# Differential attention: scores and logits on two 64-row tiles of the TensorE array, pair copies on ScalarE, one pass over sixteen sequences

## The chip, the cores and the metric

The kernel runs on 1 core of a Trainium2 chip. The metric is the time of one whole execution on the device, in microseconds (us). It computes four layers one after another; only one stage of it, the differential attention of the second layer, is changed.

## The reference, cut to what matters

For each of 16 sequences of 512 tokens the stage takes q, k and v of 16 heads. A head has two halves (c = 0, 1) of 8 numbers for q and k, and 16 numbers for v:

```python
s_c  = q_c @ k_c.T * HD ** -0.5            # 512 x 512 for each half
a    = softmax(s_0) - lam * softmax(s_1)   # lam: one number from four small vectors
o    = a @ v                               # 512 x 16 for each head
o    = o * rsqrt(mean(o ** 2) + EPS) * w_sub * (1 - LAMBDA_INIT)
out  = concat(o) @ w_proj + b_proj         # 512 x 256
```

The softmax takes its maximum over each row of s_c. q and k are held as three bf16 parts each, and a score is the sum of six products of parts (`PRODUCTS`), laid along the contraction: 6 x 8 = 48 rows (`KROWS`).

## The kernel before, in words

`phase_c1b` holds the changed stage. `phase_c1a` ahead of it writes the parts of q and k (`qk_parts`) and v (`v1`) to memory; `phase_c2` after it reads its result `s1`.

The stage has a block of its own ahead of the loop: `load_once` brings in the small weights and waits for them (L1064), then VectorE clears all of `ks` (L1086), ScalarE and VectorE write the constant rows of `ks` (L1106), and lambda is worked out. After it comes a loop over 2 passes of `RUN` = 8 sequences; every pass is a block, so it drains and clears its semaphores.

Within a pass all engines walk through the same list of steps, written out by hand. A step s belongs to a head and a block of 128 rows of a sequence; 64 steps (`UNITS`) are a sequence. The kinds of work are:

- Score tiles (L1239): 128 queries x 512 keys of one half, contraction 96 rows (`SROWS`): the 48 rows of the half asked for and 48 rows of zeros in `ks`, which stand where the other half's queries are. Two a step. Each fills one of three PSUM banks that are taken in turn; VectorE reads it once for its row maximum (L1348) and frees the bank. The bank for a tile is waited for as `tile_read` of the third tile before it.
- Every 16 steps (`GSTEPS`, four heads) the maxima are split into three bf16 parts on VectorE (`split_max`, L1372, at step 15 of each 16), transposed (a "maxima" tile, L1245, step 1 of the next 16), copied (L1354) and sent by two DMAs of ScalarE's queue (L1317) into rows 96 to 101 of `qs`, so that the logits come out of TensorE with the maximum already subtracted.
- Logits (L1274), `LAG` = 23 steps behind the scores: for a unit u two matmuls with 102 rows, keys along the partitions, into one of two slots of two banks. ScalarE takes the exponential of both banks at once (L1325) into `pT`.
- Every second step a mix (L1290): four fp32 matmuls with 32 columns each, into one bank (`ps[..., 6]`), which sum v times the exponentials; ScalarE copies the bank out every 8 steps (L1331, `ao`).
- Every 8 steps a "pair" tile: four transposes of `ao` (L1251) into a bank of the ring of three, and a copy into `ot` by VectorE (L1359).
- Once a sequence the finish: reciprocals (L1391), six GpSimd operations (L1414 on), a sum, a root on ScalarE and a reciprocal (L1397 to L1401), two "oT" tiles (L1256, L1363), two "proj" tiles (L1261, L1367), and a store.

TensorE's order in a step sets how these meet:

```python
for t in tiles(s)[:1]:     # the first score tile
    tile(*t)
if 0 <= u < units:
    logits(u)
for t in tiles(s)[1:]:     # the second score tile, then maxima, pair, oT, proj
    tile(*t)
if u >= 4 and (u - 4) % 2 == 0 and (u - 4) // 2 < units // 2:
    mix((u - 4) // 2)
```

SyncE's queue gathers the rows of q and k for a sequence: 24 DMAs of 128 KB (L1216), from the moment that the exponentials of the sequence before the last are done, then v (L1219), then the store of an earlier one (L1202).

Of the kernel before, what the change touches and what calls it, by code (L numbers as in the profile page):

```python
# [6 lines left out]
F32 = mybir.dt.float32  # L7
BF16 = mybir.dt.bfloat16
# [4 lines left out]
P = 128  # L13
# [867 lines left out]
SROWS = 2 * KROWS  # L881
AROWS = SROWS + 2 * SPLIT
# [5 lines left out]
RING = 6  # L888
SLOTS_C1, LAG_C1 = 4, 3
RUN = 8  # L890
# [163 lines left out]
def phase_c1b(nc, c, d, count=B):  # L1054

    with ExitStack() as ctx:
# [18 lines left out]
        own = ph.sb("own", [P, 2], BF16)  # L1075

        qs = ph.sb("qs", [AROWS, 2, HEADS, S], BF16)
        ks = ph.sb("ks", [AROWS, 2, 2, HEADS, S], BF16)
        v1 = ph.sb("v1", [P, 2, Q, HEADS, 32])

        summed = None
        with nc.Block() as block:
            @block.vector
            def _(dve):
                nonlocal summed
                V(nc.vector.memset(ks[0:SROWS, :, :, :, :].bitcast(F32), 0.0))  # L1086
                V(nc.vector.memset(v1[:, :, :, :, HV:], 0.0))
                V(nc.vector.tensor_copy(identb[:, :], ident[:, :]))
                V(nc.vector.tensor_scalar(w_sub[:, :], w_sub[:, :], 1.0 - LAMBDA_INIT, None, ALU.mult))
                link(dve, V, nc.vector.tensor_tensor(lp[:, :, :], lams[:, 0:4:2, :], lams[:, 1:4:2, :], ALU.mult))  # L1090
                V(nc.vector.memset(v1[:, :, :, :, HV:HV + 1], 1.0))
                summed = link(dve, V, nc.vector.tensor_reduce(le[:, :], lp[:, :, :], AX.X, ALU.add))


            @block.gpsimd
            def _(pool):
                link(pool, G, nc.gpsimd.memset(own[SROWS:AROWS, :], 1.0))
                for half, base, mult in ((0, SPLIT - 1, -1), (1, -SPLIT, 1)):
                    cell = own[SROWS:AROWS, half:half + 1]
                    link(pool, G, nc.gpsimd.affine_select(out=cell, in_=cell, compare_op=ALU.is_ge, fill=0.0, base=base,  # L1100
                                                          pattern=[[0, 1]], channel_multiplier=mult))

            def own_rows(engine, copy, done, slot):
                engine.wait_ge(G.sem, 3)
                for half in range(2):
                    done(copy(ks[SROWS:AROWS, slot, half, :, :],  # L1106
                              own[SROWS:AROWS, half:half + 1].unsqueeze(2).broadcast_to([AROWS - SROWS, HEADS, S])))

            @block.vector
            def _(dve):  # L1110
                own_rows(dve, nc.vector.tensor_copy, V, 0)

            @block.scalar
            def _(act):
                own_rows(act, nc.scalar.copy, A, 1)

            @block.scalar
            def _(act):
                act.wait_ge(V.sem, summed)
                A(nc.scalar.activation(le[:, :], le[:, :], ACT.Exp))  # L1120

            @block.vector
            def _(dve):
                dve.wait_ge(A.sem, 3)
                V(nc.vector.scalar_tensor_tensor(lam[:, :], le[:, 0:1], LAMBDA_INIT, le[:, 1:2], ALU.add, ALU.subtract))
        ph.clear()

        vin = ph.sb("vin", [P, Q, DM])
        mx = ph.sb("mx", [P, 2, Q, 2, GH])
# [3 lines left out]
        pT = ph.sb("pT", [P, RING, 2, S])  # L1133
        ao = ph.sb("ao", [P, 2, S])
# [23 lines left out]
        PAIR_AT = 14  # L1158
        SQUARES, OT_AT, PROJ_AT = 6, 11, 14
        last_pair = [LAG + PAIR_AT + 8 * (8 * n + 7) for n in range(run)]  # L1160
        steps = last_pair[-1] + PROJ_AT + 1

        def pair_at(s):

# [1549 lines left out]
```

## Time and profile before

| | |
|---|---|
| median of 3 runs (lowest to highest) | 7320.98 us (7307.09 to 7324.34) |
| span of the profiled execution | 7317.2 us |
| PE busy, DVE busy, ACT busy over the span | 82%, 54%, 36% |
| mean granted TensorE clock | 0.903 of full |
| the stage: first DMA, first score, last score, last store issued | 1854.46, 1945.6, 3901.4, 3959.7 us |
| score tiles, exponentials in the stage | 2048, 1024 |

The profile has no own time for the profiled execution beside its span; the span lies within the spread of the runs, 3.8 us under their median. PE, DVE, ACT, POOL and SP are TensorE, VectorE, ScalarE, GpSimd and SyncE; PEld is TensorE's weight load. The granted clock is a share of 2.4 GHz, with 0.50 for 1.2 GHz.

### The profile page before, as it was taken

To read this page: it belongs to the slowest core of one execution; us is meant where nothing else is said; L and a number is where in the kernel's file an instruction comes from. 1 tells how busy PE (TensorE), PEld (TensorE's weight loads), DVE (VectorE), ACT (ScalarE), POOL (GpSimd) and SP (SyncE) were. 2 spreads that over 40 slices of the span, in tenths; PEclk is the share of its full clock that TensorE was granted. 3 is DMA by queue.
4 is the path that set the end of the run, shared out by engine and by line. 5 is a ranking of instruction groups with operands and counts; after the bars stand their busy time and mean duration, and the time that the engine had idled before them with its cause. 6 is when DMAs were issued, how large, how long until landed. Compare 5 with 4: busy or idle time off the path is not lost. (4 is left out here: it accounts for less than half of the span.)

```text
span 7317.2 us, 72365 instructions
## 1 busy us (share of the span) xinstructions
PE 5997.7 (82%) x24900; PEld 3140.3 (43%) x24900; DVE 3961.0 (54%) x8373; ACT 2629.7 (36%) x3435; POOL 1035.5 (14%) x721
## 2 busy tenths in 40 slices
PE   5876887777498988689897989599979978698998
PEld 3544453234133322123332444356545644355667
DVE  5776774134488886588884323255535547422221
ACT  3443442134265655356564323233223314111100
POOL 2232332025001011010101111000000000211112
PEclk8888888989699999799998999799989989899999
DMA  0000003666414230332321111100000003222245
GB/s 22 18 14 13 19 19 102 201 199 201 66 25 47 26 46 7 42 44 29 47 25 45 66 58 64 36 12 12 15 9 18 12 18 121 82 80 75 81 118 138
DMA packets 368448, 415.40 MB, mean 57 GB/s; under 512 B 25120, under 2 KB 342305, under 8 KB 367905
## 3 DMA queue, kind: packets, MB, share of 16 engines
q1 hardware_dynamic: 360032, 392.58, 22.0%
q0 software_dynamic: 6144, 16.79, 0.8%
q8 instruction: 194, 3.18, 0.2%
q10 hardware_dynamic: 1920, 1.57, 0.1%
q14 instruction: 158, 1.29, 0.1%
HBM read 289.75 MB, written 119.54 MB: 56 GB/s over the span
## 5 line engine op out<-in xcount | busy, mean ns | idle before, releaser
L1348 DVE TENSOR_REDUCE c1b_mx<-c1b_psum 128x1 f32<-128x512 f32 x2048 | 1294.4, 685 | 349.9 <-PE c1b_psum L1239 347.9
L1325 ACT ACTIVATE c1b_pT<-c1b_psum 128x1024 f32<-128x1024 f32 x1024 | 991.9, 1023 | 601.9 <-PE c1b_psum L1274 535.2
L1239 PE MATMUL c1b_psum<-c1b_ks,c1b_qs 96*128 96x512 bf16 x2048 | 744.6, 401 | 240.3 <-DMA c1b_ks<-scratch_qk_parts 163.7
L1274 PE MATMUL c1b_psum<-c1b_qs,c1b_ks 102*128 102x512 bf16 x2048 | 629.7, 390 | 77.5 <-DMA c1b_qs<-c1b_mT 75.7
L1239 PEld LDWEIGHTS c1b_psum<-c1b_ks,c1b_qs 96*128 96x128 bf16 x2048 | 201.3, 98 | 939.1 <-DVE c1b_mx L1348 537.4
L1290 PE MATMUL c1b_psum<-c1b_pT,c1b_v 128*32 128x512 f32 x4096 | 573.4, 628 | 0.2
L2487 PE MATMUL d_psum<-d_xT,d_w 128*128 128x512 f32 x1024 | 446.9, 597 | 1.8 <-DVE d_xT L2506 1.8
L621 POOL TENSOR_TENSOR a_gm<-a_gm,a_t 128x512 f32<-128x512 f32 x240 | 323.7, 1349 | 155.2 <-DVE a_t L609 128.5
L609 DVE SCALAR_TENSOR_TENSOR a_t<-a_ex,a_bdt,a_psum 128x128 f32<-128x128 f32 x1024 | 278.8, 343 | 91.0 <-PE a_psum L587 41.8
L1274 PEld LDWEIGHTS c1b_psum<-c1b_qs,c1b_ks 102*128 102x128 bf16 x2048 | 195.8, 99 | 286.2 <-DMA c1b_qs<-c1b_mT 80.2
L2514 ACT ACTIVATE d_gate<-d_psum 128x512 f32<-128x512 f32 x128 | 76.4, 597 | 629.6 <-PE d_psum L2487 629.6
L2487 PEld LDWEIGHTS d_psum<-d_xT,d_w 128*128 128x128 f32 x1024 | 196.1, 192 | 243.4 <-issue 242.7
L2525 DVE TENSOR_TENSOR d_hT<-d_gate,d_psum 128x512 f32<-128x512 f32 x128 | 88.0, 688 | 363.2 <-PE d_psum L2487 363.2
L2588 PE MATMUL e_psum<-e_eo,e_sel 128*128 128x256 f32 x1024 | 226.1, 385 | 36.5 <-DMA e_eo<-scratch_eo 36.5
L2004 PE MATMUL c_psum<-c_down,c_r 128*128 128x256 f32 x1024 | 233.5, 381 | 24.1 <-DVE c_r L1987 24.1
L1971 PE MATMUL c_psum<-c_xnT,c_up 128*128 128x512 f32 x512 | 246.6, 604 | 0.0
L1575 PE MATMUL c_psum<-c_fT,c_w 128*128 128x512 f32 x512 | 228.3, 599 | 19.9 <-DVE c_fT L1555 13.5
L374 PE MATMUL a_psum<-a_xnT,a_w_in 128*128 128x512 f32 x512 | 239.7, 601 | 0.0
L2206 POOL TENSOR_TENSOR c_u<-c_u,c_u 128x512 f32<-128x512 f32 x16 | 20.2, 1264 | 1549.1 <-DVE c_u L2200 1549.1
L2588 PEld LDWEIGHTS e_psum<-e_eo,e_sel 128*128 128x128 f32 x1024 | 197.7, 193 | 64.9 <-DMA e_eo<-scratch_eo 37.3
L1596 PE MATMUL c_psum<-c_hT,c_w 128*128 128x512 f32 x512 | 224.7, 592 | 0.0
L2498 PE MATMUL d_psum<-d_w,d_hT 128*128 128x256 f32 x1024 | 223.7, 379 | 0.0
(401 smaller groups left out, 9775.2 us busy)
## 6 DMA issues: line engine op xcount, KB each, us to landing
b_w<-in_w SPq DMA_DIRECT2D x64, 1024.0 KB, 10.3
scratch_qk_parts<-c1a_parts SPq DMA_DIRECT2D x64, 384.0 KB, 2.6
c1b_qs<-scratch_qk_parts SPq DMA_DIRECT2D x192, 128.0 KB
c1b_ks<-scratch_qk_parts SPq DMA_DIRECT2D x192, 128.0 KB
c_x<-scratch_x SPq DMA_DIRECT2D x48, 512.0 KB, 4.0
d_w<-in_w SPq DMA_DIRECT2D x48, 512.0 KB, 6.2
c_w<-in_w SPq DMA_DIRECT2D x16, 1024.0 KB, 8.1
scratch_x<-c_x SPq DMA_DIRECT2D x32, 512.0 KB, 2.9
```

Of the source, the lines that this page charges most:

```text
L374: last = nc.tensor.matmul(ps[:, bank, :], w_in[:, k, e * P:(e + 1) * P], xnT[:, k, :], start=k == 0, stop=k == KD - 1)
L609: last = nc.vector.scalar_tensor_tensor(t1[:, n % RT, cut], ex[:, n % RE, cut], bdt[:, q, n:n + 1], ps[:, spread[n % 2], cut], ALU.mult, A ...
L621: summed(nc.gpsimd.tensor_tensor(gm[:, :], gm[:, :], t1[:, n % RT, :], ALU.add))
L1239: last = nc.tensor.matmul(ps[:, bank, :], qs[0:SROWS, slot, hc // 2, m * P:(m + 1) * P], ks[0:SROWS, slot, hc % 2, hc // 2, :], start=True ...
L1274: last = nc.tensor.matmul(ps[:, 2 + 2 * (u % 2) + half, :], ks[:, n % 2, half, head, m * P:(m + 1) * P], qs[:, n % 2, head, :], start=True ...
L1290: last = nc.tensor.matmul(ps[row:row + 32, 6, :], v1[:, n % 2, m, head, :], pT[:, (2 * w + i) % RING, half, :], start=m == 0, stop=m == Q - 1,
L1325: prob_made(nc.scalar.activation(pT[:, u % RING, :, :], ps[:, b0:b0 + 2, :], ACT.Exp, scale=HD ** -0.5))
L1348: tile_read(nc.vector.tensor_reduce(mx[:, g % 2, m, half, head % GH:head % GH + 1], ps[:, bank, :], AX.X, ALU.max, negate=True))
L1971: last = nc.tensor.matmul(ps[:, b2 + e % 2, :], w, xnT[:, k, :], start=k == 0, stop=k == KD - 1)
L2004: last = nc.tensor.matmul(ps[:, b0 + q // 2, q % 2 * DM:(q % 2 + 1) * DM], r2[:, e, q * P:(q + 1) * P], w, start=e == 0, stop=e == N - 1)
L2487: last = nc.tensor.matmul(ps[:, bank + i % 2, :], w[:, j % 2, k, f * P:(f + 1) * P], xT[:, j % 2, k, h * 512:(h + 1) * 512], start=k == 0, ...
L2588: last = nc.tensor.matmul(ps[:, b0 + q // 2, q % 2 * DM:(q % 2 + 1) * DM], sel[:, e, q * P:(q + 1) * P], eo[:, e, :], start=e == 0, stop=e ...
```

## The change

1. `qs` and `ks` have 128 partitions. Half 0 of all heads stands in rows 0 to 47, half 1 in rows 64 to 111. A score tile contracts 48 rows (L1239 before), a logit matmul 51 (48 and the three of the maximum). There are no zero rows; the constant rows are ones, set by four memsets of VectorE.
2. TensorE issues both score tiles of a step ahead of the logits (`tiles(s)[:2]`), the rest after.
3. The three banks of the ring are 0, 1, 2, the logits have 3 to 6, the mix has 7. The copy of a pair tile moves from VectorE to ScalarE, where it stands in the next step behind that step's exponential; it has a semaphore of its own (`pair_done`).
4. One pass over all 16 sequences, with no loop; the block of its own ahead is gone. The first sequence is gathered in four groups of heads (96 DMAs of 32 KB), the first group ahead of v and of the small weights; `phase_c1b` begins with these.
5. `pT` holds 8 units (6 before), `ao` four (two before). The finish of a sequence is spread out: reciprocals 2 steps later, the sum at +12 (before +6), oT at +19 (+11), proj at +22 (+14).

The bytes gathered, the number of score tiles, exponentials, mixes, transposes and copies stay the same.

```diff
-SROWS = 2 * KROWS
-AROWS = SROWS + 2 * SPLIT
+HALF = P // 2
-RING = 6
+RING = 16
+PAIR_AT, SQUARES, OT_AT, PROJ_AT = 14, 12, 19, 22
-RUN = 8
...
-        run = min(count, RUN)
+        run = count
...
-                V(nc.vector.memset(ks[0:SROWS, :, :, :, :].bitcast(F32), 0.0))
...
+                for slot in range(2):
+                    for half in range(2):
+                        row = HALF * half + 32
+                        ones_set(nc.vector.memset(ks[row:row + 32, slot, :, :].bitcast(F32), one_pair))
...
+                for i in range(NG):
+                    heads = slice(GH * i, GH * (i + 1))
+                    for r in range(len(PRODUCTS)):
+                        if i == 0 and HD * (r + 1) > 32:
+                            sp.wait_ge(ones_set.sem, 2)
+                        gather(sp, 0, r, heads, qk_first[i])
...
-                            last = nc.tensor.matmul(ps[:, bank, :], qs[0:SROWS, slot, hc // 2, m * P:(m + 1) * P],
-                                                    ks[0:SROWS, slot, hc % 2, hc // 2, :], start=True, stop=True)
+                        rows = slice(HALF * half, HALF * half + KROWS)
+                        last = nc.tensor.matmul(ps[:, bank, :], qs[rows, slot, head, m * P:(m + 1) * P],
+                                                ks[rows, slot, head, :], start=True, stop=True)
...
-                            last = nc.tensor.matmul(ps[:, 2 + 2 * (u % 2) + half, :], ks[:, n % 2, half, head, m * P:(m + 1) * P],
-                                                    qs[:, n % 2, head, :], start=True, stop=True)
+                        rows = slice(HALF * half, HALF * half + KROWS + SPLIT)
+                        last = nc.tensor.matmul(ps[:, 3 + 2 * (u % 2) + half, :], ks[rows, n % 2, head, m * P:(m + 1) * P],
+                                                qs[rows, n % 2, head, :], start=True, stop=True)
...
-                        for t in tiles(s)[:1]:
+                    for t in tiles(s)[:2]:
                         tile(*t)
                     u = s - LAG
                     if 0 <= u < units:
                         logits(u)
-                        for t in tiles(s)[1:]:
+                    for t in tiles(s)[2:]:
                         tile(*t)
...
                         prob_made(nc.scalar.activation(...Exp...))
+                    for t in tiles(s - 1) if s else []:
+                        if t[0] == "pair":
...
+                            act.wait_ge(tile_made.sem, at + 1)
...
+                            pair_done(nc.scalar.copy(
+                                ot[:, :, h:h + 2, :, :].rearrange("p q h c e -> p q (h c e)"),
+                                ps[:, at % 3, :].rearrange("p (q r) -> p q r", q=Q)))
...
-                            tile_read(nc.vector.tensor_copy(
-                                ot[:, :, 2 * p:2 * p + 2, :, :].rearrange("p q h c e -> p q (h c e)"),
-                                ps[:, bank, :].rearrange("p (q r) -> p q r", q=Q)))
```

## Rows read from the trace of the kernel before

**Rows 1.** Part 5 of the page: VectorE's reads of the score tiles.
```profile
L1348 DVE TENSOR_REDUCE c1b_mx<-c1b_psum 128x1 f32<-128x512 f32 x2048 | 1294.4, 685 | 349.9 <-PE c1b_psum L1239 347.9
```
**Rows 2.** Timeline (start us, us), TensorE: last score of two steps, mix, next score.
```profile
2855.17 0.38 PE L1239 MATMUL c1b_psum<-c1b_ks,c1b_qs 96*128 96x512 bf16 x1
2855.48 1.06 PE L1290 MATMUL c1b_psum<-c1b_pT,c1b_v 128*32 128x512 f32 x8
...
2856.48 0.39 PE L1239 MATMUL c1b_psum<-c1b_ks,c1b_qs 96*128 96x512 bf16 x1
```
**Rows 3.** Timeline of the same two steps: logits, reads of the scores, exponentials.
```profile
2856.71 0.60 PE L1274 MATMUL c1b_psum<-c1b_qs,c1b_ks 102*128 102x512 bf16 x2
2856.91 2.54 DVE L1348 TENSOR_REDUCE c1b_mx<-c1b_psum 128x1 f32<-128x512 f32 x4 [0.30 <-PE c1b_psum L1239]
...
2857.34 1.94 ACT L1325 ACTIVATE c1b_pT<-c1b_psum 128x1024 f32<-128x1024 f32 x2
```
**Rows 4.** Timeline, VectorE: reads ahead of a split of the maxima, and after it.
```profile
2839.35 1.89 DVE L1348 TENSOR_REDUCE c1b_mx<-c1b_psum 128x1 f32<-128x512 f32 x3
...
2842.04 2.48 DVE L1348 TENSOR_REDUCE c1b_mx<-c1b_psum 128x1 f32<-128x512 f32 x4
```
**Rows 5.** Timeline: a read of a score, and the weight load that waited for its bank.
```profile
2346.60 1.28 DVE L1348 TENSOR_REDUCE c1b_mx<-c1b_psum 128x1 f32<-128x512 f32 x2
...
2347.33 0.10 PEld L1239 LDWEIGHTS c1b_psum<-c1b_ks,c1b_qs 96*128 96x128 bf16 x1 [0.90 <-DVE c1b_mx L1348]
```
**Rows 6.** Timeline: a copy of the mix's bank by ScalarE, then a pair tile.
```profile
2856.61 0.58 ACT L1331 COPY c1b_ao<-c1b_psum 128x512 f32<-128x512 f32 x1 [0.17 <-PE c1b_psum L1290]
...
2861.14 0.66 PE L1251 MATMUL c1b_psum<-c_ident,c1b_ao 128*128 128x128 f32 x4
...
2861.72 1.06 PE L1290 MATMUL c1b_psum<-c1b_pT,c1b_v 128*32 128x512 f32 x8
```
**Rows 7.** Timeline, TensorE: a maxima tile, and the score after the mix that follows it.
```profile
2843.38 0.34 PE L1245 MATMUL c1b_psum<-c1b_identb,c1b_mparts 128*24 128x128 bf16 x3 [0.20 <-DVE c1b_mx L1348]
...
2844.56 0.39 PE L1239 MATMUL c1b_psum<-c1b_ks,c1b_qs 96*128 96x512 bf16 x1
```
**Rows 8.** Timeline, VectorE: copies of the maxima, one every 16 steps: first, four, last.
```profile
1968.68 0.40 DVE L1354 COPY c1b_mT<-c1b_psum 24x512 bf16<-24x512 bf16 x1
...
2405.18 0.40 DVE L1354 COPY c1b_mT<-c1b_psum 24x512 bf16<-24x512 bf16 x1
...
2429.64 0.40 DVE L1354 COPY c1b_mT<-c1b_psum 24x512 bf16<-24x512 bf16 x1
...
2458.48 0.40 DVE L1354 COPY c1b_mT<-c1b_psum 24x512 bf16<-24x512 bf16 x1
...
2498.40 0.40 DVE L1354 COPY c1b_mT<-c1b_psum 24x512 bf16<-24x512 bf16 x1
...
3904.31 0.41 DVE L1354 COPY c1b_mT<-c1b_psum 24x512 bf16<-24x512 bf16 x1 [0.57 <-PE c1b_psum L1245]
```
**Rows 9.** Timeline, VectorE: the first cast of a split that meets GpSimd's finish.
```profile
2805.68 1.69 DVE L1376 CAST c1b_mparts<-c1b_mx 128x32 bf16<-128x32 f32 x1
```
**Rows 10.** Timeline: logits that waited for the maxima's DMA while a gather ran.
```profile
2356.44 0.13 PEld L1274 LDWEIGHTS c1b_psum<-c1b_qs,c1b_ks 102*128 102x128 bf16 x2 [5.27 <-DMA c1b_qs<-c1b_mT]
```
**Rows 11.** Timeline: the stage's start, up to its first score.
```profile
1854.46 0.39 SPq L140 DMA_DIRECT2D c1b_w_proj<-in_w_proj  x1
...
1865.77 13.71 DVE L1086 MEMSET c1b_ks<- 96x16384 f32 x1 [20.84 <-issue]
...
1892.42 0.37 SPq L1216 DMA_DIRECT2D c1b_qs<-scratch_qk_parts  x1
...
1945.61 0.13 PEld L1239 LDWEIGHTS c1b_psum<-c1b_ks,c1b_qs 96*128 96x128 bf16 x2 [99.03 <-DMA c1b_ks<-scratch_qk_parts]
```
**Rows 12.** Windows while only scores run: us, busy of PE, PEld, DVE, ACT, POOL, PEclk, DMA, GB/s.
```profile
1945.00:1983.00 38.00, 28.04 (x51) 5.20 (x51) 29.26 (x52) 1.28 (x1) 1.04 (x1) 0.50 0.58 73
```
**Rows 13.** Timeline: a mix after TensorE had been idle for some us.
```profile
2811.51 2.12 PE L1290 MATMUL c1b_psum<-c1b_pT,c1b_v 128*32 128x512 f32 x8
```

More of the change, by code:

```diff
@@ L1074, in phase_c1b @@
         identb = ph.sb("identb", [P, P], BF16)
-        own = ph.sb("own", [P, 2], BF16)
-        qs = ph.sb("qs", [AROWS, 2, HEADS, S], BF16)
-        ks = ph.sb("ks", [AROWS, 2, 2, HEADS, S], BF16)
+        qs = ph.sb("qs", [P, 2, HEADS, S], BF16)
+        ks = ph.sb("ks", [P, 2, HEADS, S], BF16)
         v1 = ph.sb("v1", [P, 2, Q, HEADS, 32])
[L1081 to L1085, printed above, removed]
-                V(nc.vector.memset(ks[0:SROWS, :, :, :, :].bitcast(F32), 0.0))
[L1087 to L1125, printed above, removed]
@@ L1152, in phase_c1b, with pair_tile_step @@
+        run = count
         groups, units, pairs = run * NG, run * UNITS, run * HEADS // 2
         GATHERS = 2 * 2 * len(PRODUCTS)
-        PAIR_AT = 14
-        SQUARES, OT_AT, PROJ_AT = 6, 11, 14
-        last_pair = [LAG + PAIR_AT + 8 * (8 * n + 7) for n in range(run)]
+        CONSTS = 16 * 7
+        def pair_tile_step(j):
+            return LAG + PAIR_AT + 2 * Q * j
+        last_pair = [pair_tile_step(HEADS // 2 * (n + 1) - 1) for n in range(run)]
         steps = last_pair[-1] + PROJ_AT + 1
-        def pair_at(s):
-            u = s - LAG - PAIR_AT
-            return u // 8 if u >= 0 and u % 8 == 0 and u // 8 < pairs else None
@@ L1168, in group_at @@
         def group_at(s):
             return s // GSTEPS - 1 if s % GSTEPS == 1 and s > 1 and s // GSTEPS <= groups else None
-        RING_BANKS = (0, 1, 7)
         def tiles(s):
-            out = [("score", k // (2 * UNITS), k % (2 * UNITS)) for k in (2 * s, 2 * s + 1) if k < 2 * units]
+            out = [("score", s // UNITS, 2 * (s % UNITS) + half) for half in range(2) if s < units]
             if group_at(s) is not None:
                 out += [("maxima", group_at(s), 0)]
-            if pair_at(s) is not None:
-                out += [("pair", pair_at(s), 0)]
+            p = (s - LAG - PAIR_AT) // (2 * Q)
@@ L1182, in tiles @@
+            if 0 <= p < pairs and s == pair_tile_step(p):
+                out += [("pair", p, 0)]
             for n in range(run):
@@ L1187, in tiles, with done_until @@
             return out
+        order = [t[0] for s in range(steps) for t in tiles(s)]
+        pair_counts = [sum(k == "pair" for k in order[:i + 1]) for i in range(len(order))]
         def tiles_until(step):
             return sum(len(tiles(s)) for s in range(step + 1))
+        def done_until(step):
+            return sum(t[0] != "pair" for s in range(step + 1) for t in tiles(s))
         def unit(u):
@@ L1440 @@
+        ph.clear()
 E1, H1 = 8, 4 * DM
```

484 lines of the change are left out of this document (260 added, 224 removed).

## The prediction

> **What bounds the kernel now.** I began with the page: its costliest group is VectorE's read of the 2048 score tiles, 685 ns each [rows 1], which suggests a stage bound by VectorE. The timeline of two steps says otherwise. VectorE reads four tiles in 2.54 us and then sits idle for 0.30 us, waiting for a score [rows 3]. Back to back its reads start (2.48 - 0.685) / 3 = 0.598 us apart [rows 1, 4], so four of them need 2.39 us, while the two steps take 2.83 us. TensorE has no gap: two matmuls in 0.60 us, where one lasts 0.38, are 0.22 apart [rows 2, 3], so eight (four scores, four logits) are 1.72 us; from the last score to the mix are 0.31, which is 0.09 more than 0.22, and from the mix to the next score 1.00 [rows 2]; together 2.83. In the plain steady state TensorE is the bound, by 0.44 us over VectorE.
>
> Second view: the copies of the maxima, one every 16 steps. Undisturbed they are 2429.64 - 2405.18 = 24.46 us apart. The interval in which a finish starts has 28.84, the one in which it ends and a gather runs has 39.92 [rows 8]. From the first copy to the last are 1935.6 us for 63 intervals. The first score starts at 1945.61, 91.2 us after the stage's first DMA [rows 11].
>
> **The change, part by part. (a) The start.** Now: small weights and clearing until 1892.42, then 53.2 us for all 24 gathers of the first sequence [rows 11]. After: gathers begin where the weights' DMA did, at 1854.5, and the first score needs a quarter of the bytes, 53.2 / 4 = 13.3 us. Beside it VectorE sets ones; 16384 numbers a partition took 13.71 us [rows 11], four times 4096 take the same, and the reads stand behind them. The first score comes at about 1868.5, **77 us earlier**. The gathers for steps 16 and on take 13.3 us a group, the scores of 16 steps 32 x 0.598 = 19.1 us, so they stay ahead; v and the small weights eat most of that slack, which I put at nothing, with 10 us as its bound. The gather of the second sequence, which now ends soon after the first score, will run beside the first sequence's maxima: one more stall as in [rows 10], 5.3 us and some slow clock, **+8**.
>
> **(b) The plain two steps.** The zero rows go and halves use different rows, so I let two matmuls of different halves stream together. TensorE's own work falls by up to four slots of 0.22 in eight, but the order changes too. Names: in a step with a mix the tiles are A0, B0, in the next A1, B1, then A0', B0'. With three banks B0' takes A1's bank. Now four matmuls stand between A1 and B1, and the ring's wait is over before TensorE comes to it. After, B0' must wait for A1's read, and B0' stands ahead of its logits and mix, which stand ahead of A1'. That is a closed chain:
> - B0 to its logits' second matmul 0.22 (same rows), to the mix 0.31, to A1 1.00 [rows 2]: 1.53.
> - A1 to the start of its read 0.43 (2856.48 to 2856.91), the read 0.685 [rows 1 to 3], its end (2346.60 + 0.685) to the load of the score that takes its bank, 2347.33, 0.05 [rows 5]: 1.16.
>
> The sum is **2.69 us**, against 2.83. TensorE then has idle time, and 0.14 is all that the halving of its work buys. VectorE's 2.39 would be reached if the chain were 0.3 shorter.
>
> The switch of tiling between score and mix is in both kernels: its visible cost is the 0.09 above. I keep it; below, nothing; above, a drain of each of the two switches by a matmul's 0.38 less its 0.22, 0.16 each. The Trainium skill (TensorEngine Tiling (Array Packing), Key Properties) says that changing the tiling mode drains TensorE; taken as that upper bound it makes the cycle 3.01 us, slower than now.
>
> **(c) The two steps with a pair tile** (every fourth). Now the pair adds 0.58 on TensorE (2861.14 to 2861.72 [rows 6]), and the two steps take 3.41. After, its bank is freed by ScalarE behind the next step's exponential, and that needs logits behind mix, A1 and B1. The tile that takes the bank is A0'. So: B0 to the pair 0.22 + 0.30, pair 0.58, mix 1.00, A1 beside B1, logits' second matmul 0.22, exponential 0.41 after that (2857.34 less 2856.93 [rows 3]), 0.92 until the next ScalarE operation (1.94 less the 1.02 of one [rows 3]), the copy 0.58 [rows 6], 0.05 [rows 5]. That is **4.28 us**, 0.87 more than now. VectorE's 0.68 for the copy is taken away, but VectorE waits here. This is where the gain of (b) goes: 3 x 0.14 = 0.42 won, 0.87 lost in 8 steps.
>
> **(d) Sixteen steps.** Four plain cycles 10.76, two with a pair 8.56. One with the maxima tile: 2844.56 - 2843.38 = 1.18 for it with its mix [rows 7] in place of 1.00: 2.87. One with a split: the reads resume 2842.04 - (2839.35 + 1.89) = 0.80 after the last one ended, where back to back they overlap by 0.09, so 0.89 on VectorE [rows 4]; A1's read starts 0.59 later than in the chain (B0's read is 1.06 after B0, plus 0.60 and 0.89, against 1.96): 3.28. Sum **25.5 us**, against 24.46: over 63 intervals +66.
>
> **(e) Finish and gather.** They cost a sequence (28.84 - 24.46) + (39.92 - 24.46) = 19.8 us [rows 8]. The reciprocals now come behind the split at step 15 and not two steps ahead of it, so its casts no longer meet GpSimd: a cast that took 1.69 us in place of some 0.18 [rows 9] and a like one after it, together 3.2 with what follows. The copy of a maximum still travels beside a gather, and the logits still wait [rows 10]. The root on ScalarE keeps its place between exponentials. I keep 16.7 a sequence, for 15 finishes.
>
> **(f) Passes.** One pass has neither the drain nor the second fill. New first to last copy: 63 x 25.5 + 15 x 16.7 + 7 (the first interval, at low clock, as now) + 8 (from (a)) = 1872, against 1935.6: -64. The end of the stage (last copy to last store, 55 us) stays, with +2 for pair copies on ScalarE, which sets the pace there. The SyncE queue keeps its order; 41 steps of at least 1.34 us, 55 us, cover a gather of about 45. The larger rings of `pT` and `ao` take waits away that are not seen last now: nothing.
>
> **Sum:** -77 - 64 + 2 = -139 against the profiled execution's span of 7317.2 gives 7178; the runs' median is 3.8 above that span. I say **7185 us**.
>
> **The rivals.**
> 1. *The row tiles do not overlap.* No row here shows two row tiles. In favour of overlap: four column tiles do, as the mix's eight records end in 1.06 us [rows 2]. Against: those differ in columns, not rows. Then each chain grows by 0.22, eight times in 16 steps: 64 x 1.76 = 113 us, so 7295. The Trainium skill (TensorE: Matmul & The Clock Gate, Part 3) has row tiles start about 4 ns apart; by it this rival falls. This is also the case in which the change does not do what it says.
> 2. *VectorE's floor.* If the copies off VectorE are what counts and the ring hides its waits (the chain of (b) is too long by 0.3 and that of (c) by 1.9), 16 steps take 32 x 0.598 + 0.89 + 0.40 = 20.4 us: 63 x 5.1 = 321 less, 6865. Half of it is 7025. For: VectorE is the next busiest. Against: each link of the chain is a row. The Trainium skill (TensorEngine Tiling (Array Packing), PSUM Bottleneck) says that tiling speeds up TensorE but not the emptying of PSUM, and would have both ScalarE and VectorE do that, which points to this floor.
> 3. *The clock, the slower side.* While only scores ran, 0.6 us apart, TensorE was granted 0.50 [rows 12], and after an idle time a mix took 2.12 us, not 1.06 [rows 13]. In the new pair cycle TensorE is idle for 4.28 - 2.5 = 1.8 us. If its clock fell to 1.2 GHz there and stayed, the plain chain is 0.43 + 0.4 + 2.0 + 1.3 = 4.1 us, a pair cycle some 6, and 16 steps about 10.3 more than 25.5: 64 x 10.3 = 660, so 7845. It decides once the stage is at 1.2 GHz for 139 / 660 = a fifth of its steps. Against: the rest of the chain keeps TensorE streaming for 2.1 of 2.69 us.
>
> **How the numbers follow.** Forecast 0.55, rival 1 0.16, rival 2 (anything below 7070) 0.16, rival 3 0.13. The range takes in the forecast with its unknowns (the start 10, the drains, 16.7 a sequence by 3) and rival 1, and reaches the upper edge of rival 2: 7060 to 7305. A measurement tells 0.3%, 22 us, from no change. Faster: forecast, rival 2 and half of rival 1 (7295 lies 26 below the median): 0.78. The same: 0.09. Slower: rival 3, 0.13.
>
> **What would show it.** Right: the first score about 14 us after the stage's first DMA; A1 to B0' 1.16 us apart and VectorE idle for 0.3 in a plain cycle; after a pair tile a wait for ScalarE's copy ahead of A0', and VectorE idle for over 1 us; copies of the maxima 25.5 us apart; short casts in every split; logits waiting for the maxima's DMA once a sequence. Wrong: intervals of 27 with scores 0.22 apart (rival 1); below 24 with VectorE back to back (rival 2); a granted clock well below 1.00 in steps with no DMA (rival 3); or scores of the first sequence waiting for a head group's gather.

## The result, and the profile after

The changed kernel takes **7245.8 us** (median of 4 runs, 7237.8 to 7258.6), the kernel before 7321.4 (4 runs). The ratio is 0.9904, 95% interval 0.9892 to 0.9916: 75.6 us less, where 136 were forecast. It lies in the range, on the side that was given 0.78, but with little over half of the gain forecast. The profiled execution took 7258.6 us, 12.8 above its median, with a span of 7257.0.

**The score tiles.** Part 5 of the page after, which answers to [rows 1] (busy us, mean ns | idle before, releaser):

```profile
L1336 DVE TENSOR_REDUCE c1b_mx<-c1b_psum 128x1 f32<-128x512 f32 x2048 | 1282.8, 684 | 480.2 <-PE c1b_psum L1208 479.5
...
L1208 PE MATMUL c1b_psum<-c1b_ks,c1b_qs 48*128 48x512 bf16 x2048 | 613.3, 426 | 366.8 <-ACT c1b_ot L1306 198.1
L1208 PEld LDWEIGHTS c1b_psum<-c1b_ks,c1b_qs 48*128 48x128 bf16 x2048 | 140.8, 96 | 1209.8 <-DVE c1b_mx L1336 738.7
```

The read costs what it did. What is new is the releaser of TensorE's scores: for 198.1 us they wait for ScalarE's copy of the pair (line 1306).

**The steps.** The timeline of TensorE after, one plain cycle of two steps and one with a pair:

```profile
2347.77 0.39 PE L1208 MATMUL c1b_psum<-c1b_ks,c1b_qs 48*128 48x512 bf16 x1 [0.35 <-DVE c1b_mx L1336]
2347.77 0.60 PE L1248 MATMUL c1b_psum<-c1b_qs,c1b_ks 51*128 51x512 bf16 x2
2348.30 1.06 PE L1262 MATMUL c1b_psum<-c1b_pT,c1b_v 128*32 128x512 f32 x8
2349.30 0.39 PE L1208 MATMUL c1b_psum<-c1b_ks,c1b_qs 48*128 48x512 bf16 x2
...
2350.47 0.39 PE L1208 MATMUL c1b_psum<-c1b_ks,c1b_qs 48*128 48x512 bf16 x1 [0.35 <-DVE c1b_mx L1336]
2350.48 0.60 PE L1248 MATMUL c1b_psum<-c1b_qs,c1b_ks 51*128 51x512 bf16 x2
2351.07 0.66 PE L1222 MATMUL c1b_psum<-c_ident,c1b_ao 128*128 128x128 f32 x4
2351.66 1.06 PE L1262 MATMUL c1b_psum<-c1b_pT,c1b_v 128*32 128x512 f32 x8
2352.65 0.39 PE L1208 MATMUL c1b_psum<-c1b_ks,c1b_qs 48*128 48x512 bf16 x2
...
2354.86 0.39 PE L1208 MATMUL c1b_psum<-c1b_ks,c1b_qs 48*128 48x512 bf16 x2 [1.60 <-ACT c1b_ot L1306]
```

Two scores ("x2") take 0.39 us together, as long as one: the row tiles overlap. The plain cycle is 2350.47 - 2347.77 = 2.70 us and its closing wait is for VectorE; the pair cycle is 2354.86 - 2350.47 = 4.39 and its closing wait is for ScalarE. The other two engines in the same stretch:

```profile
2353.30 1.02 ACT L1297 ACTIVATE c1b_pT<-c1b_psum 128x1024 f32<-128x1024 f32 x1 [1.16 <-PE c1b_psum L1248]
2354.22 0.58 ACT L1306 COPY c1b_ot<-c1b_psum 128x512 f32<-128x512 f32 x1
```

```profile
2349.72 2.49 DVE L1336 TENSOR_REDUCE c1b_mx<-c1b_psum 128x1 f32<-128x512 f32 x4 [0.22 <-PE c1b_psum L1208]
2353.08 1.29 DVE L1336 TENSOR_REDUCE c1b_mx<-c1b_psum 128x1 f32<-128x512 f32 x2 [0.87 <-PE c1b_psum L1208]
2355.28 1.29 DVE L1336 TENSOR_REDUCE c1b_mx<-c1b_psum 128x1 f32<-128x512 f32 x2 [0.92 <-PE c1b_psum L1208]
```

The pair's transposes begin at 2351.07 and are over when the mix starts, 2351.66. ScalarE is idle then (1.16 us, for logits), and yet its copy starts at 2354.22: it stands behind the next exponential. VectorE starves for 0.87 and 0.92.

**Sixteen steps, and the finish.** Copies of the maxima after, which answer to [rows 8]: the first, four around a sequence's finish, the last.

```profile
1889.24 0.40 DVE L1342 COPY c1b_mT<-c1b_psum 24x512 bf16<-24x512 bf16 x1
...
2135.66 0.40 DVE L1342 COPY c1b_mT<-c1b_psum 24x512 bf16<-24x512 bf16 x1
...
2162.61 0.40 DVE L1342 COPY c1b_mT<-c1b_psum 24x512 bf16<-24x512 bf16 x1
...
2206.48 0.40 DVE L1342 COPY c1b_mT<-c1b_psum 24x512 bf16<-24x512 bf16 x1
...
2235.99 0.40 DVE L1342 COPY c1b_mT<-c1b_psum 24x512 bf16<-24x512 bf16 x1
...
3841.88 0.41 DVE L1342 COPY c1b_mT<-c1b_psum 24x512 bf16<-24x512 bf16 x1 [0.57 <-PE c1b_psum L1216]
```

Undisturbed intervals are 25.80 us (24.46 before). Around the finish stand 26.95, 43.87 and 29.51. From the first copy to the last are 1952.6 us. Inside the 43.87, TensorE's weight loads and VectorE's timeline show a stall, and the windows a low clock after it; two windows with hardly any DMA stand around it (columns: us, busy of PE, PEld, DVE, ACT, POOL, PEclk, DMA, GB/s):

```profile
2179.70 0.10 PEld L1248 LDWEIGHTS c1b_psum<-c1b_qs,c1b_ks 51*128 51x128 bf16 x2 [7.14 <-DMA c1b_qs<-c1b_mT]
```

```profile
2182.75 2.48 DVE L1336 TENSOR_REDUCE c1b_mx<-c1b_psum 128x1 f32<-128x512 f32 x4 [8.57 <-PE c1b_psum L1208]
2185.15 1.21 DVE L1400 TENSOR_REDUCE c1b_ms<-c1b_o 128x64 f32<-128x1024 f32 x1
...
2190.03 0.55 DVE L1404 RECIPROCAL c1b_ms<-c1b_ms 128x64 f32<-128x64 f32 x1 [1.77 <-ACT c1b_ms L1319]
```

```profile
1945.00:1983.00 38.00, 29.01 (x208) 6.95 (x207) 31.05 (x57) 26.44 (x30) 1.04 (x1) 1.00 0.02 5
...
2180.00:2210.00 30.00, 26.72 (x122) 7.14 (x121) 19.85 (x34) 17.08 (x19) 5.32 (x3) 0.64 0.45 53
...
2490.00:2500.00 10.00, 8.90 (x44) 1.52 (x44) 6.29 (x12) 6.17 (x8) 0.00 (x0) 0.66 0.01 2
```

The logits wait 7.14 us for the maxima's DMA while the gather runs, as in [rows 10]; the mean granted clock of the next 30 us is 0.64, with 0.50 (1.2 GHz) in 2180 to 2188 and again in 2192 to 2204. The squares' reduce, the root and the reciprocal (lines 1400 to 1404) come only behind the stall. The root stands between two table loads on ScalarE, each longer than the root itself:

```profile
2188.44 1.28 ACT L1319 ACT_TABLE_LOAD   x1
2189.74 0.26 ACT L1319 ACTIVATE c1b_ms<-c1b_ms 128x64 f32<-128x64 f32 x1
2190.01 1.28 ACT L1297 ACT_TABLE_LOAD   x1
```

**The start**, which answers to [rows 11], and the first read of a score:

```profile
1849.85 0.57 SPq L1153 DMA_DIRECT2D c1b_ks<-scratch_qk_parts  x1
```

```profile
1863.63 0.13 PEld L1208 LDWEIGHTS c1b_psum<-c1b_ks,c1b_qs 48*128 48x128 bf16 x3 [22.13 <-DMA c1b_ks<-scratch_qk_parts]
...
1866.83 1.28 DVE L1336 TENSOR_REDUCE c1b_mx<-c1b_psum 128x1 f32<-128x512 f32 x2
```

### The profile page after: what moved, and what is told of

Same layout as the page of the kernel before. It is cut to its first block and busy times, and to the rows that moved or that the text cites. A ratio compares the mean times of both kernels' runs of the same rounds, so it can differ in the third digit from the quotient of the medians.

```text
span 7257.0 us, 71631 instructions
## 1 busy us (share of the span) xinstructions
PE 5812.1 (80%) x24900; PEld 2952.0 (41%) x24900; DVE 3813.1 (53%) x8244; ACT 2709.7 (37%) x3560; POOL 1033.8 (14%) x720
## 5 line engine op out<-in xcount | busy, mean ns | idle before, releaser
L1297 ACT ACTIVATE c1b_pT<-c1b_psum 128x1024 f32<-128x1024 f32 x1024 | 1029.1, 1025 | 729.1 <-PE c1b_psum L1248 693.0
L1208 PE MATMUL c1b_psum<-c1b_ks,c1b_qs 48*128 48x512 bf16 x2048 | 613.3, 426 | 366.8 <-ACT c1b_ot L1306 198.1
L1208 PEld LDWEIGHTS c1b_psum<-c1b_ks,c1b_qs 48*128 48x128 bf16 x2048 | 140.8, 96 | 1209.8 <-DVE c1b_mx L1336 738.7
L1262 PE MATMUL c1b_psum<-c1b_pT,c1b_v 128*32 128x512 f32 x4096 | 627.9, 683 | 0.7 <-ACT c1b_ao L1312 0.6
L1248 PE MATMUL c1b_psum<-c1b_qs,c1b_ks 51*128 51x512 bf16 x2048 | 527.4, 419 | 104.0 <-DMA c1b_qs<-c1b_mT 101.0
L1579 PE MATMUL c_psum<-c_fT,c_w 128*128 128x512 f32 x512 | 228.3, 599 | 19.9 <-DVE c_fT L1559 13.5
L1986 ACT ACTIVATE c_r<-c_psum 128x512 f32<-128x512 f32 x192 | 110.9, 592 | 314.3 <-PE c_psum L1978 271.0
L2592 PEld LDWEIGHTS e_psum<-e_eo,e_sel 128*128 128x128 f32 x1024 | 198.1, 194 | 63.9 <-DMA e_eo<-scratch_eo 36.1
```

The costliest lines, as they stand in the source:

```text
L1208: last = nc.tensor.matmul(ps[:, bank, :], qs[rows, slot, head, m * P:(m + 1) * P], ks[rows, slot, head, :], start=True, stop=True)
L1248: last = nc.tensor.matmul(ps[:, 3 + 2 * (u % 2) + half, :], ks[rows, n % 2, head, m * P:(m + 1) * P], qs[rows, n % 2, head, :], start=True ...
L1262: last = nc.tensor.matmul(ps[32 * i:32 * i + 32, 7, :], v1[:, n % 2, m, head, :], pT[:, (4 * w + i) % RING, :], start=m == 0, stop=m == Q - 1,
L1297: prob_made(nc.scalar.activation(pT[:, t % RING:t % RING + 2, :], ps[:, bank:bank + 2, :], ACT.Exp, scale=HD ** -0.5))
L2592: last = nc.tensor.matmul(ps[:, b0 + q // 2, q % 2 * DM:(q % 2 + 1) * DM], sel[:, e, q * P:(q + 1) * P], eo[:, e, :], start=e == 0, stop=e ...
```

## The experiments

Each is an edit of the changed kernel, beside runs of the kernel before on the same chip. "Stage" is first to last copy of the maxima. "Extra" is what a finish and gather add: stage less 63 undisturbed intervals, less what the first two intervals took over two undisturbed ones, divided by 15. "Waits" are TensorE's weight loads for the maxima's DMA, us in so many times. Undisturbed, stage, extra and waits come from one profiled execution each. Runs 1 to 4, 5 to 8, 9 to 11 and 12 were measured in four groups, each with its own runs of the kernel before, whose medians were 7312.6, 7316.1, 7318.2 and 7316.7 us (7321.4 beside the change); a difference in us between groups is uncertain by some 9 us for that alone.

| run | us | ratio to before | 95% interval | undisturbed | stage | extra | waits |
|---|---|---|---|---|---|---|---|
| the change | 7245.8 | 0.9904 | 0.9892 to 0.9916 | 25.80 | 1952.6 | 20.7 | 105.9 in 16 |
| 1 pair copy on VectorE | 7110.4 | 0.9718 | 0.9700 to 0.9736 | 23.75 | 1803.7 | 19.3 | 95.1 in 16 |
| 2 one score ahead | 7219.4 | 0.9865 | 0.9850 to 0.9880 | 25.4 to 26.6 | 1913.6 | | 108.2 in 16 |
| 3 both | 7054.9 | 0.9643 | 0.9630 to 0.9656 | 23.06 | 1753.8 | 18.8 | 136.2 in 16 |
| 4 thin gathers | 7112.0 | 0.9722 | 0.9696 to 0.9747 | 25.8 | 1829.2 | 12.6 | 15.1 in 2 |
| 5 later logits | 7143.8 | 0.9762 | 0.9744 to 0.9780 | 25.80 | 1831.4 | 13.8 | 16.5 in 13 |
| 6 both, later logits | 6993.4 | 0.9560 | 0.9538 to 0.9583 | 23.06 | 1682.5 | 14.8 | 47.6 in 16 |
| 7 pair copy ahead | 7108.4 | 0.9706 | 0.9683 to 0.9729 | 23.75 | 1813.7 | 19.9 | 97.8 in 16 |
| 8 finish where before | 7199.1 | 0.9840 | 0.9821 to 0.9858 | 25.80 | 1890.6 | 16.7 | 36.7 in 13 |
| 9 finish later | 7305.8 | 0.9986 | 0.9977 to 0.9996 | 25.80 | 1990.1 | 23.2 | 107.7 in 16 |
| 10 one, ahead, later | 7019.0 | 0.9589 | 0.9573 to 0.9605 | 23.45 | 1709.3 | 15.2 | 51.6 in 16 |
| 11 ahead, later | 7029.8 | 0.9600 | 0.9584 to 0.9616 | 23.91 | 1734.6 | 14.9 | 38.2 in 16 |
| 12 pair in a free step | 6957.5 | 0.9509 | 0.9496 to 0.9522 | 22.47 | 1648.5 | 15.1 | 52.6 in 16 |

**1. The pair's copy back on VectorE.**

```diff
-                            pair_done(nc.scalar.copy(
...
-                                ps[:, at % 3, :].rearrange("p (q r) -> p q r", q=Q)))
...
+                        pair_done(nc.vector.tensor_copy(
...
+                            ps[:, bank, :].rearrange("p (q r) -> p q r", q=Q)))
```

> The changed kernel with the pair copy back on VectorE. Theory (the tile that takes the pair's bank waits for ScalarE's copy behind the next exponential): the two steps with a pair fall from 4.39 us to about 3.3, 16 undisturbed steps from 25.80 to about 23.6, the whole by 120 to 150 us, to about 7105. Rival (VectorE's own load sets the pace, and its 0.68 us per copy was rightly taken away): 16 steps grow by 1.2, the whole by about 75 us, to 7320.

Measured 7110.4 us. VectorE's timeline there, a pair cycle:

```profile
2348.29 2.48 DVE L1331 TENSOR_REDUCE c1b_mx<-c1b_psum 128x1 f32<-128x512 f32 x4 [0.22 <-PE c1b_psum L1208]
2350.69 0.68 DVE L1323 COPY c1b_ot<-c1b_psum 128x512 f32<-128x512 f32 x1
2351.64 1.89 DVE L1331 TENSOR_REDUCE c1b_mx<-c1b_psum 128x1 f32<-128x512 f32 x3 [0.27 <-PE c1b_psum L1208]
```

The plain cycle stays 2.70, the pair cycle is 2351.64 - 2348.29 = 3.35. The 4.39 - 3.35 = 1.04 us saved in each of 124 such waits are 129 us, and 135 came out. VectorE does 0.68 us more work per pair and loses less time.

**2. One score ahead of the logits instead of two** (the pair's copy on ScalarE).

```diff
-                    for t in tiles(s)[:2]:
+                    for t in tiles(s)[:1]:
...
-                    for t in tiles(s)[2:]:
+                    for t in tiles(s)[1:]:
```

> The changed kernel with one score tile ahead of the logits and the other behind them, as before the change; pair copies stay on ScalarE. Theory (a ring of three banks whose wait stands ahead of logits and mix makes a closed chain): plain two steps fall from 2.70 us to about 2.47, a pair's stay near 4.2, 16 steps 24.5, the whole 60 to 100 us less, about 7165. Rival (the row tiles pay only where both halves stand next to each other, so parting them costs TensorE 0.22 us a step): 16 steps grow by 1.5 or more, the whole by 80 us or more.

Measured 7219.4 us, 26 less than the change: the expectation missed. The plain cycle did fall to 2.49 us (2361.92 to 2364.41 in TensorE's timeline), but a pair still ends in the same wait:

```profile
2355.60 0.39 PE L1208 MATMUL c1b_psum<-c1b_ks,c1b_qs 48*128 48x512 bf16 x1
...
2357.80 0.39 PE L1208 MATMUL c1b_psum<-c1b_ks,c1b_qs 48*128 48x512 bf16 x1 [1.59 <-ACT c1b_ot L1306]
```

The waits for the pair's copy are 197.7 us in 124 times, as before this edit. The two cycles beside a pair, 2364.41 to 2371.50, take 7.09 us, the same as the change's 2.70 + 4.39. The undisturbed 16 steps did not fall to the 24.5 us expected: most of them take 26.6, longer than the change's 25.80. The stage is 39 us shorter all the same, and most of that lies in the intervals of the gather's stall (38.6 us on average, 40.8 in the change); why is not shown. So the chain of the prediction's (b) was opened, but the 16 steps gained nothing by it while the pair's wait was there.

**3. Both edits.**

> Both edits together: one score tile ahead of the logits, pair copies on VectorE. Theory: plain two steps 2.47 us, with a pair 3.05, 16 steps about 22.2 (VectorE's floor with the copies is 21.6), the whole about 225 us less than the changed kernel, 7020. Rival of the first run: no gain over the second run, or a loss of 75 us against it.

Measured 7054.9 us. VectorE's timeline:

```profile
2343.55 9.94 DVE L1331 TENSOR_REDUCE c1b_mx<-c1b_psum 128x1 f32<-128x512 f32 x16 [0.33 <-PE c1b_psum L1208]
2353.41 0.68 DVE L1323 COPY c1b_ot<-c1b_psum 128x512 f32<-128x512 f32 x1
```

Sixteen reads run without a gap, (9.94 - 0.68) / 15 = 0.62 us apart. The chain of the prediction's (b) is gone, and VectorE is the bound in this stretch. The 16 steps, 23.06 us, fell short of the gain expected (22.2), and the logits wait longer for the DMA (136.2 us). Faster steps leave it less time, but that is not the whole of it: in run 1, whose steps are faster than the change's too, these waits are 95.1 us, and in the change 105.9.

**4. Thin gathers.**

```diff
-                        gather(sp, n, r, slice(0, HEADS), qk_in[n % 2])
+                        gather(sp, n, r, slice(0, HEADS if n < 2 else 1), qk_in[n % 2])
```

> The changed kernel, but from the third sequence on each gather brings in the q and k of one head of 16 only, with the same number of DMAs; the other heads keep an older sequence's values, so the output differs. Theory (the interval of 43 us in each sequence is long because the maxima's DMA queues behind the gather and the clock falls in that wait): these intervals fall from about 43 us to 33, the whole by 130 to 160 us. Rival (they are long because of the finish's own work): under 30 us less.

Measured 7112.0 us (2 runs), 134 less. The waits for the maxima fall to 15.1 us in 2 times and the extra from 20.7 to 12.6. From the third sequence on the kernel leaves out 15 of 16 heads of each gather, so 8 us a sequence is what these bytes cost, through that wait and what follows it. The remaining 12.6 hold the finish's own work and the thin gather; the run doesn't part them.

**5. Logits four steps later behind the scores**, so that the maxima's DMA has nine steps to land.

```diff
-LAG = GSTEPS + 7
+LAG = GSTEPS + 11
-PAIR_AT, SQUARES, OT_AT, PROJ_AT = 14, 12, 19, 22
+PAIR_AT, SQUARES, OT_AT, PROJ_AT = 18, 12, 19, 22
```

> The changed kernel with the logits four steps later behind the scores (LAG 27 for 23, PAIR_AT 18 for 14), so that the maxima's transfer has nine steps instead of five to land. Theory (the maxima's transfer queued behind the next sequence's gather stops TensorE, 105.9 us in 16 waits, and the low clock after it costs as much again): the waits for max_in fall under 10 us, the interval with finish and gather falls from 43 to 34 to 37 us, 7130 to 7180 us, with some 12 us given back at the ends. Rival (the contention of the gather slows the steps themselves, and the wait only shows it): the interval stays over 40 us and the time is 7240 to 7260. In both the undisturbed 16 steps stay 25.8.

Measured 7143.8 us, 102 less. The waits came down to 16.5 us, not quite under 10, and the time is in the theory's range; the rival fell. The row in the list of waits (us, times, longest):

```profile
PEld c1b_psum L1248 <- DMA c1b_qs<-c1b_mT: 16.5, 13, 4.4
```

The first two intervals, 34.3 us each in the change, are 25.25 and 25.86 here: what they had over 25.80 went with the same wait. The interval that now holds the finish is 35.9 us on average and the one ahead of it 28.1, where the change has 29.4 and 40.8. The edit also moves the finish within a sequence; run 9 tells the two apart.

**6. The same on run 3.**

> The same edit on the kernel with the pair's copy on VectorE and one score ahead (7055 us). Theory: 136.2 us of waits for the maxima's transfer go, 12 us come back at the ends, the interval with finish and gather falls from 34.5-39.4 to 28-31 us, undisturbed 16 steps stay 23.1: 6930 to 6980 us. Rival (VectorE back to back and the gather's contention keep the interval): 7050 to 7065.

Measured 6993.4 us, between the two ranges. It is right in sign, 62 of the 75 or more that were expected: with the shorter steps 47.6 us of waits remain, and the interval of the finish is 33.15 us, not under 31.

**7. The pair's copy on ScalarE, ahead of the exponential.**

```diff
+                    for t in tiles(s - 1) if s else []:
+                        if t[0] == "pair":
...
                     u = s - LAG
                     if 0 <= u < units:
                         act.wait_ge(logit_made.sem, u + 1)
...
-                    for t in tiles(s - 1) if s else []:
-                        if t[0] == "pair":
...
```

> The changed kernel with the pair's copy still on ScalarE, but issued ahead of the exponential of the next step instead of behind it. Theory (what costs is the queue order: the copy waits for logits that are a step away, then for their exponential): the pair cycle falls from 4.39 to 3.3-3.5 us, the undisturbed 16 steps from 25.8 to 23.6-24.0, the waits of scores for the copy from 198 us to under 40, 7105 to 7145 us, as with the copy on VectorE. Rival (ScalarE itself is too late, whatever the order, or its exponentials are now delayed and hold the logits): the cycle stays over 4.0 us and the time over 7200.

Measured 7108.4 us. ScalarE's timeline:

```profile
2344.41 2.19 ACT L1308 ACTIVATE c1b_pT<-c1b_psum 128x1024 f32<-128x1024 f32 x2 [0.52 <-PE c1b_psum L1248]
2346.49 0.58 ACT L1299 COPY c1b_ot<-c1b_psum 128x512 f32<-128x512 f32 x1
2347.76 2.19 ACT L1308 ACTIVATE c1b_pT<-c1b_psum 128x1024 f32<-128x1024 f32 x2 [0.69 <-PE c1b_psum L1248]
```

The copy now runs in the idle time before the next logits. The pair cycle is 3.35 us, exactly that of run 1: it was the place in the queue, not the engine.

**8. The finish at its old steps.**

```diff
-PAIR_AT, SQUARES, OT_AT, PROJ_AT = 14, 12, 19, 22
+PAIR_AT, SQUARES, OT_AT, PROJ_AT = 14, 6, 11, 14
```

> The changed kernel with the sequence's finish at its old places (squares 6, oT 11, projection 14 steps behind the last pair, for 12, 19, 22). Theory (the extra of the finish is its own work and the gather's contention, wherever it stands): the intervals with finish change places, 43+29.5 become one nearer 45 and 26-27, within 15 us of 7246. Rival (spreading the finish is what lengthened two intervals instead of one): 7200 or less. Third (VectorE waits for GpSimd's squares when they are asked for after 6 steps): 7260 or more.

Measured 7199.1 us: my theory fell, the rival held. The weight loads of TensorE and VectorE's timeline there, in the same sequence:

```profile
2174.22 0.10 PEld L1248 LDWEIGHTS c1b_psum<-c1b_qs,c1b_ks 51*128 51x128 bf16 x2 [2.02 <-DMA c1b_qs<-c1b_mT]
```

```profile
2157.90 0.40 DVE L1342 COPY c1b_mT<-c1b_psum 24x512 bf16<-24x512 bf16 x1
...
2164.10 1.22 DVE L1400 TENSOR_REDUCE c1b_ms<-c1b_o 128x64 f32<-128x1024 f32 x1 [1.54 <-POOL c1b_o L1425]
```

VectorE waits for GpSimd's squares and reduces them after the maxima's copy (2157.90) and before the logits that need its DMA (2174.22). The root with its two table loads on ScalarE (2164.08 to 2167.14) lies there too. That time passes while the DMA is on its way. The DMA itself is no faster: from the maxima's copy to the load that had waited for it are 17.1 us in the change (2162.61 to 2179.70) and 16.3 here, but TensorE comes to that load 9.95 us behind the copy there and 14.30 here. The wait shrinks from 7.14 to 2.02 us, over the stage from 105.9 to 36.7, while the mean from copy to load stays (16.2 us over 16 such waits, 16.1 over the 13 of this run). In the change the same work stands behind the stall and is paid in addition, in part at the low clock: in the 30 us from the end of each wait the granted clock is 0.71 on average in the change, 0.87 here, 0.92 in the kernel before. No run moves the squares alone, so that it is they and the root, and not the oT and proj tiles, which pass in the wait is read from the timeline.

**9. The finish later still, logits as in the change.**

```diff
-PAIR_AT, SQUARES, OT_AT, PROJ_AT = 14, 12, 19, 22
+PAIR_AT, SQUARES, OT_AT, PROJ_AT = 14, 20, 27, 30
```

> The changed kernel with the logits where they are and only the finish moved to where the run with later logits has it within the 64 steps of a sequence (squares 20, oT 27, projection 30 steps behind the last pair). Theory (the later logits gained by removing the wait, not by where the finish landed): the waits for the maxima's transfer stay 95 to 115 us, the interval with the gather is 36 to 39 us and the next, with the whole finish, 33 to 36, 7220 to 7250 us. Rival (the finish inside the gather's contention was what cost): 7180 or less.

Measured 7305.8 us, slower than either theory gave. The intervals are as expected in the mean (36.4 and 35.6 us), but their sum is 1.8 us more than the change's pair of intervals, and I had priced it as none. The span of the profiled execution is 39.4 us longer than the change's, 37.5 of it in the stage; the medians differ by 60, as the change's profiled execution lies 12.8 us above its median and this run's 7.7 below. Among this run's executions the slower ones were granted less clock (mean 0.888 at 7320.3 us, 0.895 at 7298.0). The waits stay (107.7 us). So run 5 owes nothing to where its squares, oT and projection landed (its reciprocals, which follow the last pair, come 8 steps later than here): with these at the same places in a sequence, the later logits are worth 162 us.

**10. One score ahead, later logits, the pair's copy ahead of the exponential.**

> One score ahead of the logits, logits four steps later, and the pair's copy on ScalarE, but ahead of the next exponential. Theory (VectorE is now the bound at 23.06 us for 16 steps, of which two pair copies are 1.4; ScalarE has the room if the order is right): 16 steps take 21.6 to 22.3 us, 6900 to 6950 us. Rival (with one score ahead ScalarE falls behind, as in the run with one score ahead alone, whatever its order): 16 steps 23.1 or more, 6990 or more.

Measured 7019.0 us, 16 steps 23.45: the theory missed, and the time is the rival's, though run 12 shows that order and place do matter. ScalarE there:

```profile
2217.47 0.58 ACT L1312 COPY c1b_ao<-c1b_psum 128x512 f32<-128x512 f32 x1 [0.48 <-PE c1b_psum L1262]
2217.95 0.59 ACT L1299 COPY c1b_ot<-c1b_psum 128x512 f32<-128x512 f32 x1
```

The pair's copy now stands behind the copy that empties the mix's bank, which waits for a mix. VectorE's reads pause for 0.93 us. Waits for the pair's copy: 140.6 us in 123 times.

**11. As 10, with both scores ahead.**

> As the last, with both scores ahead of the logits as the change has them. Theory (the parts add up: 7108 us with the copy ahead, less the 102 us that the later logits gained): 7000 to 7030 us, undisturbed 16 steps 23.75, so one score ahead is worth 80 to 110 us once the rest is right. Rival (the gains overlap): 7040 or more.

Measured 7029.8 us, 16 steps 23.91: at the upper end of the theory, while one score ahead is worth 11 us here, not 80 to 110. The waits for the pair's copy are the same in both (140.8 and 140.6 us in 123 times), which points to ScalarE's queue as what took that gain in run 10; both scores ahead with the pair one step earlier was not run.

**12. As 10, the pair's transposes one step earlier.**

```diff
-PAIR_AT, SQUARES, OT_AT, PROJ_AT = 18, 12, 19, 22
+PAIR_AT, SQUARES, OT_AT, PROJ_AT = 17, 13, 20, 23
```

> As the run with one score ahead, later logits and the pair's copy ahead of the exponential (7019 us), with the pair's transposes one step earlier (PAIR_AT 17 for 18; squares, oT and projection keep their steps): a step without the mix, and its copy on ScalarE then isn't queued behind the copy that empties the mix's bank. Theory (in that run the pair cycle still cost 3.4 us because the copy came behind the other copy, 0.6 us, and the transposes shared their step with the eight mix matmuls): the pair's copy ends before the next score asks for its bank, the waits of scores for it (140.6 us) fall under 40, 16 steps take 21.0 to 22.5 us, 6880 to 6960 us. Rival (what holds the 16 steps at 23.4 is the rotation of three banks, wherever the copy stands): 23.0 or more, 6990 to 7030 us.

Measured **6957.5 us** (5 runs, 6951.5 to 6965.8): 4.9% under the kernel before, 4.0% under the change. ScalarE, then VectorE:

```profile
2216.31 1.02 ACT L1308 ACTIVATE c1b_pT<-c1b_psum 128x1024 f32<-128x1024 f32 x1 [0.55 <-PE c1b_psum L1248]
2217.23 0.58 ACT L1299 COPY c1b_ot<-c1b_psum 128x512 f32<-128x512 f32 x1
2217.70 1.04 ACT L1308 ACTIVATE c1b_pT<-c1b_psum 128x1024 f32<-128x1024 f32 x1
2218.89 0.58 ACT L1312 COPY c1b_ao<-c1b_psum 128x512 f32<-128x512 f32 x1
```

```profile
2209.83 8.74 DVE L1336 TENSOR_REDUCE c1b_mx<-c1b_psum 128x1 f32<-128x512 f32 x14
2219.18 2.48 DVE L1336 TENSOR_REDUCE c1b_mx<-c1b_psum 128x1 f32<-128x512 f32 x4 [0.60 <-PE c1b_psum L1208]
```

The two copies stand apart, with an exponential between. The waits for the pair's copy are 41.9 us in 50 times (40 was the bound named), and 22.47 us for 16 steps is just inside what was expected. It beats run 6 by 36 us, which is 63 times the difference in 16 steps (23.06 - 22.47 = 0.59). Two pair copies of 0.68 us are off VectorE in 16 steps, which was the aim of that part of the change and more than covers it, but the pair's step moved too, and run 6 with the pair one step earlier was not run: how the gain divides is not shown.

## Why the prediction was right in sign and wrong in size

- **(a) The start.** First score at 1863.6 (forecast 1868.5), 14 us after the stage's first DMA as said, but that DMA came at 1849.85 and not 1854.5. The first read is at 1866.8, once VectorE's four memsets of ones, 3.47 us each, were over; the first copy 79.4 us earlier (77). The stall of the first sequence came, 17.0 us in the first two intervals where +7 and +8 stood.
- **(b) The plain two steps.** 2.70 us (2.69), closed by A1's read, VectorE idle for 0.22 and not 0.30. The drains at the upper bound, 3.01 us, are excluded. (Eight slots of 0.22 us are 1.76, not 1.72; with the 0.09 and 1.00 that gives 2.85, not 2.83. The 2.83 is the measured period of the kernel before, so the forecast doesn't hang on the slip.)
- **(c) The pair cycle.** 4.39 us (4.28), the wait for ScalarE where it was said to be; VectorE's idle time came as two pauses of 0.87 and 0.92, not one of over 1 us. Runs 1 and 7 show its cause by two edits that end in the same 3.35.
- **(d) Sixteen steps.** 25.80 us (25.5): 63 x 0.30 = 19 us of the error.
- **(e) Finish and gather: the step that failed.** I kept 16.7 us a sequence from the kernel before, and did not cost that the diff also moves the squares, the oT and the projection from 6, 11, 14 to 12, 19, 22 steps behind the last pair. It measured 20.7: (20.7 - 16.7) x 15 = 60 us in the profiled executions, most of the error. The other half of the step was right: the interval in which a finish starts is 1.15 us over an undisturbed one (26.95), where it was 4.38 over, so the 3.2 for the reciprocals and casts was gained. Run 8 puts the squares, the oT and the projection back and finds 16.7 and 7199 us, 14 from the forecast; by the medians they are worth 47 us. At the old places VectorE's wait for GpSimd, the reduce and the root pass while the maxima's DMA is under way; at the new ones both are paid. Run 9, with the finish after 20 steps, has 23.2 us; its waits are those of the change (107.7 us), so this further 2.5 has another cause, which is open. Run 4 shows the other part, the gather, and run 5 that the wait can be designed away.
- **(f) The sum.** In the profiled executions: stage 1952.6 against 1872, which is 63 x 0.30 + 2 + 60 = 81, less 2.4 won at the start: 79 us, the distance from 7178 to the span of 7257.0. By the medians, 7185 against 7245.8, the error is 61. From the last copy to the end of the program were +2.2 us against the +2 forecast, by luck: the stage's own end (last copy to last store) is 0.7 us shorter, and the rest is in the stages behind it, which did not change. The sum itself gives 7178 + 3.8 = 7182, 3 us below the 7185 that was said.
- **Rival 1** fell: two scores "x2" in 0.39 us. The Trainium skill (TensorE: Matmul & The Clock Gate, Part 3) has row tiles start within nanoseconds of each other, and the trace agrees: the two end within 0.01 us of the time of one.
- **Rival 2** was excluded for this order of work by the chain, and the experiments name the two things in the way: the place of one copy in ScalarE's queue, and two scores ahead of the logits. With both out of the way VectorE's reads run with few gaps: 23.06 us with the pair's copies (run 3), 22.47 without (run 12). The floor of 20.4 was not reached: reads follow each other by 0.62, not 0.598 us, and 16 steps hold pauses at the pair and the maxima. The Trainium skill (TensorEngine Tiling (Array Packing), PSUM Bottleneck) would have both engines empty PSUM. The trace agrees only under a condition: in the change the move to ScalarE costs 135 us against run 1; behind no other wait, and with the pair's step moved as well, run 12 is 36 us faster than run 6, which has the copy on VectorE.
- **Rival 3** did not come as a lasting state: the new steps run at a granted 1.00 in 1945 to 1983 us, with pair cycles among them. Slow stretches are those after a stall, like the 0.64 above, and short dips such as the 0.66 in 2490 to 2500, which has almost no DMA and whose cause is open. Another comes right behind the pair's wait at 2354.86: the mix at 2355.39 takes 1.93 us for 1.06. Such dips cost little: the intervals without gather or stall are 0.7 us a sequence longer on average than their usual 25.80 and 26.95, some 11 us over the stage, which the forecast didn't have. The mean over the span is 0.896, before it was 0.903.

## What to carry to other kernels

Moving work to an idle engine is priced by where it lands in that engine's queue: ask what the instruction ahead of it waits for, and who waits for the bank meanwhile (here 1.04 us, 124 times). A price taken over from the old profile holds only while every step behind it stays put; constants that a diff moves quietly can uncover work which a stall used to hide. When a stall comes from a DMA that has too few steps to land, move its consumer later, or put work that must be done anyway into the wait. Faster steps can lengthen the wait (136.2 us in run 3 against 105.9; 47.6 in run 6 against 16.5 in run 5), though not always (95.1 in run 1).

## What the runs showed of the hardware that was not expected

The same wait is worth more than its length. Removing some 89 us of waits in run 5 gained 102 us although its ends are longer, and with the finish in the same places (run 9) 162 us. The windows show why in part: in the 30 us after the stall shown above the granted clock is 0.64 on average, part of it at 0.50, while DMA moves 53 GB/s. It need not be so: after waits of 2 to 10 us in the kernel before it was 0.92 on average, and in the change the waits and the finish's pauses follow one another. Which share is clock and which contention was not separated. One more: with hardly any DMA, run 5's and the change's undisturbed 16 steps agree to 0.01 us, so in such a steady state a single interval shows a gain of 0.2%. Run 2, where they scatter from 25.4 to 26.6, shows that this has to be seen first.
